# Two attention layers over sorted windows and a feed forward: the last stages kept in SBUF as tiles of quarters and channels, the first layer's output turned on chip for the next gather

### What is the reference?

```python
# B, C, N = 16, 32, 512; ctx holds coordinates; f is layernorm(x) over N
inds = [window_inds(argsort(key)) for key in keys(coords)]      # 4 sort orders, windows of 10
def layer(f, W_lin, W_conv, perm):
    x = concat([f, gather(f, inds) - f])[..., perm]             # (points, 10, 4 heads x 64)
    attn = softmax(x x^T / sqrt(32)) x                          # within each window of 10
    h = W_conv (attn W_lin^T + b_lin)
    return lrelu(instance_norm(h, over points and window)).max(over window)
feats1 = layer(feats, W_lin1, W_conv1, perm1)                   # 32 channels
feats2 = layer(feats1^T, W_lin2, W_conv2, perm2)                # 64 channels
h3 = einsum('oc,bcn->bon', W_conv3, concat([feats, feats1, feats2]))
x1 = x + lrelu(instance_norm(h3, over n))
q = layernorm(x1)                                               # over the 512 positions of a row
x2 = x1 + q + softmax_over_batches(q_l q_l^T / sqrt(32)) q_l    # one 16 x 16 attention per position l
g, u = layernorm(x2) @ gate^T, layernorm(x2) @ up^T
return x2 + (silu(g) * u) @ down^T
```

### What was edited?

The closing step of the first layer bends each pair of batches on its own, stores them in two halves, and also turns them on chip with TensorE and splits them into the three bf16 parts in `by_point`; the orders of the first two batches are loaded during that step. The second gather no longer loads or turns feature rows. In both gathers the scaling of the weights moves from ahead of the first one-hot tile into the loop over the batches, at batches 2, 4 and 6. The second layer's attention aggregates the statistics of a pair when that pair is done. The closing step of the second layer, the mixing and the batch attention become one block, `finish_on_chip`: the products of mixing are formed directly as tiles of 4 quarters x 32 channels, with the two halves of the features in two accumulating matmuls; mean and variance of a row are joined from its quarters by a matmul with an averaging matrix; the mask is added to the scores in PSUM by a matmul; the stage copy moves to ScalarE and `x1 + queries` to GpSimd; the message's sum of step i-1 stands inside step i. The feed forward reads `x2_quarters` in SBUF, again joins quarter statistics, and loads x2 in row layout from DRAM only for the last sum. `mapped` and `by_point` share `room`; `vectors`, the first orders and `x2_quarters` share another tile. `close_layer` loses its store for the second layer, and `mix_features` and `batch_attention` are gone.

```diff
+def load_orders(engine, g, tile, b, loaded):
+    orders = g["orders"]
+    engine.dma_start(tile, bass.AP(orders.tensor, orders.offset + b * N, [[0, P], [B * N, METHODS], [1, N]])).then_inc(loaded, 16)
...
+            for b in range(early, B):
+                if b - ORDERS >= early:
                     sp.wait_ge(hot_ready, 4 * (b - ORDERS + 1))
-                load_orders(b)
+                load_orders(sp, g, ordered[:, b % ORDERS], b, order_in[b % ORDERS])
                 if b == ORDERS:
                     for piece in range(2 * HEADS):
                         load_centre(sp, g, layer, centre, 0, piece, centre_in)
...
-                dve.wait_ge(order_in[b % ORDERS], 16 * (b // ORDERS + 1))
+                if b >= early:
+                    dve.wait_ge(order_in[b % ORDERS], 16 * ((b - early) // ORDERS + 1 if b % ORDERS < early else b // ORDERS + 1))
                 for c in range(4):
-                    vec.tensor_scalar(hot[:, b % 2, c], ordered[:, b % ORDERS], g["point"][:, c:c + 1], None,
+                    vec.tensor_scalar(hot[:, b % 2, c], orders_of(b), g["point"][:, c:c + 1], None,
                                       ALU.is_equal).then_inc(hot_ready, 1)
...
+            def find_top():
+                vec.memset(ones_row, 1.0)
+                link(vec.tensor_scalar(w_low[:], both[:], -1.0, None, ALU.mult))
+                link(vec.tensor_tensor(w_scaled[:], both[:], w_low[:], ALU.max))
+                vec.tensor_reduce(w_top[:], w_scaled[:].rearrange("p n o -> p (n o)"), AX_X, ALU.max).then_inc(w_top_ready, 1)
+            def spread_top():
+                dve.wait_ge(top_turned, 1)
+                vec.tensor_reduce(top[:], scale[0:1, 0:P], AX_X, ALU.max).then_inc(top_ready, 1)
...
+            for b in range(B):
                 make_hot(b)
+                if b == 2:
+                    find_top()
+                if b == 4:
+                    spread_top()
+                if b == 6:
+                    scale_weights()
                 if b == 5:
                     dve.wait_ge(rows_ready, 2)
...
             for b in range(1, B):
                 one_batch(b)
+                if b == 2:
+                    pe.wait_ge(w_top_ready, 1)
+                    nc.tensor.transpose(scale[0:1, 0:P], w_top[:], g["ident"][:]).then_inc(top_turned, 1)
+                if b == 4:
+                    pe.wait_ge(top_ready, 1)
+                    nc.tensor.matmul(scale[:, P:P + 1], ones_row, top[:], start=True, stop=True).then_inc(top_spread, 1)
                 to_heads_of(b - 1)
...
+                if b == 8:
...
+                if layer == 1 and u == UNITS - 1 and pair + 1 < PAIRS:
+                    dve.wait_ge(closed, n + 3)
+                    for gh in range(GH):
+                        vec.bn_aggr(strip_stats[:, pair, gh, :], hstats[:, pair, gh].rearrange("p u s -> p (u s)"))
...
+            for t in range(RT):
+                for r in range(2):
+                    pe.wait_ge(relu_ready, 2 * t + r + 1)
+                    for k in range(2):
+                        ins = nc.tensor.transpose(turned[:, t, k, r, :], hmax[:, 2 * t + r, 0, k * P:(k + 1) * P], g["ident"][:])
+                ins.then_inc(turned_ready, 1)
...
+                if t < RT:
+                    act.wait_ge(turned_ready, t + 1)
+                    for half in range(2):
+                        nc.scalar.activation(part_half(part_of(by_point, 0, t), half), turned_half(t, half), ACT.Copy)\
+                            .then_inc(high_ready, 1)
+                if t >= 1:
+                    act.wait_ge(left_ready, 2 * t)
+                    nc.scalar.activation(part_of(by_point, 1, t - 1), rest[:, t - 1], ACT.Copy).then_inc(middle_ready, 1)
+        @block.gpsimd
+        def _(pool):
+            for t in range(RT):
+                pool.wait_ge(middle_ready, t + 1)
+                nc.gpsimd.tensor_tensor(part_of(by_point, 2, t), rest[:, t], part_of(by_point, 1, t), ALU.subtract)
...
+            def bend(pair):
+                dve.wait_ge(normed_ready, pair + 1)
+                vec.scalar_tensor_tensor(hmax[:, pair], hmax[:, pair], 0.2, hmax[:, pair], ALU.mult, ALU.max)\
+                    .then_inc(relu_ready, 1)
+            def take_left(t):
+                dve.wait_ge(high_ready, 2 * t + 2)
+                for half in range(2):
+                    vec.tensor_tensor(part_half(rest[:, t], half), turned_half(t, half),
+                                      part_half(part_of(by_point, 0, t), half), ALU.subtract).then_inc(left_ready, 1)
...
+                vec.tensor_scalar(hmax[:, pair, 0], hmax[:, pair, 0], shift[:, pair, 0:1], rstd[:, pair, 0:1],
+                                  ALU.subtract, ALU.mult).then_inc(normed_ready, 1)
+                if pair >= 1:
+                    bend(pair - 1)
+                if pair >= 4 and pair % 2 == 0:
+                    take_left(pair // 2 - 2)
+            bend(PAIRS - 1)
+            for t in range(2, RT):
+                take_left(t)
...
+            for b in range(2):
+                load_orders(sp, g, g["first_orders"][:, b], b, orders_in)
...
+            for pairs in (slice(0, PAIRS // 2), slice(PAIRS // 2, PAIRS)):
+                sp.wait_ge(relu_ready, pairs.stop)
+                for strip in range(STRIPS):
+                    batch, half = strip // 2, strip % 2
+                    sp.dma_start(by_pair[batch][C:C + O, pairs, half * STRIP:(half + 1) * STRIP],
+                                 hmax[strip * O:(strip + 1) * O, pairs, 0, :]).then_inc(stored, 16)
+            sp.wait_ge(orders_in, 32)
+            sp.wait_ge(stored, 32 * STRIPS)
...
+def finish_on_chip(nc, g, hmax, hstats, strip_stats, sorted_rows):
...
+            for copy in range(2):
+                sp.dma_start(w_mix[:, :, copy, :], g["w_mix"].rearrange("o (k f) -> o k f", k=2)).then_inc(w_in, 16)
+            for t in range(FOUR):
+                some = g["feats"][t * BPT:(t + 1) * BPT, 0:64].rearrange("b f n -> f b n")
+                for half in range(2):
+                    sp.dma_start(first[64 * half:64 * half + 64, t * BPT:(t + 1) * BPT, :],
+                                 some[:, :, half * STRIP:(half + 1) * STRIP]).then_inc(first_in[t], 16)
+        @block.gpsimd
+        def _(pool):
+            pool.wait_ge(queries_ready, 1)
+            for t in range(FOUR):
+                nc.gpsimd.tensor_tensor(of_four(base, t), of_four(x1, t), of_four(queries, t), ALU.add).then_inc(base_ready, 1)
...
+            pe.wait_ge(w_in, 32)
+            for kind in range(2):
+                nc.tensor.transpose(misc[:, kind * C:(kind + 1) * C], w_mix[:, kind].rearrange("o d f -> o (d f)"),
+                                    g["ident"][0:C, 0:C])
+            mm(misc[:, P:2 * P], g["average"][0][:], g["average"][1][:], start=True, stop=True).then_inc(w_turned, 1)
+            pe.wait_ge(aggregated, 1)
+            mm(of_batches[0], g["average"][layer][:], strip_stats[:, :, :, 0], start=True, stop=True).then_inc(mean_done, 1)
+            pe.wait_ge(spread_ready, 1)
+            mm(of_batches[1], g["average"][layer][:], strip_stats[:, :, :, 1], start=True, stop=True).then_inc(var_done, 1)
...
+            for t in range(FOUR):
+                pe.wait_ge(first_in[t], 32)
+                for k in range(4):
+                    rows, at = slice(k // 2 * 64, k // 2 * 64 + 64), k % 2 * QL
+                    mm(products[k * C:(k + 1) * C, t, :], w_first[rows], first[rows, 4 * t:4 * t + 4, at:at + QL],
+                       start=True, stop=False, skip_group_check=True)
+            for t in range(FOUR):
+                pe.wait_ge(relu_ready, 2 * t + 2)
+                for k in range(4):
+                    rows, at = slice(k // 2 * 64, k // 2 * 64 + 64), k % 2 * QL
+                    ins = mm(products[k * C:(k + 1) * C, t, :], w_last[rows], hmax[rows, 2 * t:2 * t + 2, :, at:at + QL],
+                             start=False, stop=True, skip_group_check=True)
                 ins.then_inc(products_ready, 1)
...
+                for b in range(4 * t, 4 * t + 4):
+                    ins = vec.bn_stats(parts[:, b, :], tile[:, b, :])
+                link(ins)
+                for b in range(4 * t, 4 * t + 4):
+                    ins = vec.bn_aggr(quarter_stats[:, b, :], parts[:, b, :])
+                return ins
+            def join_quarters(time, after):
+                after.then_inc(q_aggregated, 1)
+                dve.wait_ge(q_mean_done, time + 1)
+                link(vec.tensor_copy(q_mean[:], sums[:, 2 + 2 * time]))
+                link(vec.tensor_tensor(q_work[:, 0], quarter_stats[:, :, 0], q_mean[:], ALU.subtract))
+                link(vec.tensor_tensor(q_work[:, 0], q_work[:, 0], q_work[:, 0], ALU.mult))
+                vec.tensor_tensor(quarter_stats[:, :, 1], quarter_stats[:, :, 1], q_work[:, 0], ALU.add).then_inc(q_spread, 1)
+                dve.wait_ge(q_var_done, time + 1)
```

(99 more changed lines are left out.)

461 lines of the change are left out of this document (179 added, 282 removed).

### What did one profiled run look like?

One profiled execution on the slowest core, in us unless ns is written; L12 is line 12 of the kernel. 1 busy time (PEld: TensorE's weight loads), 2 busy tenths in 40 slices (PEclk: granted clock), 3 DMA queues, 4 the chain that ended last, 5 costly groups with the idle time before them and its releaser, 6 DMA issues. The chain is left out here.

```text
span 1473.0 us, 112189 instructions
## 1 busy us (share of the span) xinstructions
PE 1132.8 (77%) x50971; PEld 821.6 (56%) x50971; DVE 1022.2 (69%) x2494; ACT 715.7 (49%) x1407; POOL 744.7 (51%) x615
## 2 busy tenths in 40 slices
PE   3400598999999999189699999999999961142998
PEld 3300235677777776143588888888888850031443
DVE  7999687999999999576466665656656653463341
ACT  5610134666666666033576776767767740011330
POOL 4020016999999998021577777677777720000120
PEclk9755699999999999589799999999999985555999
DMA  7410662222232222364455555555555524402001
GB/s 223 142 29 4 139 121 55 71 73 71 73 76 73 73 68 49 66 163 118 101 138 141 143 136 146 136 143 144 136 145 136 136 50 151 107 4 57 1 0 29
DMA packets 101890, 142.33 MB, mean 97 GB/s; under 512 B 20124, under 2 KB 89368, under 8 KB 101784
## 3 DMA queue, kind: packets, MB, share of 16 engines
q1 hardware_dynamic: 91320, 118.08, 32.4%
q10 hardware_dynamic: 7936, 12.02, 3.8%
q0 software_dynamic: 2528, 11.01, 2.3%
HBM read 46.85 MB, written 7.41 MB: 37 GB/s over the span
## 5 line engine op out<-in xcount | busy, mean ns | idle before, releaser
L1026 POOL TENSOR_TENSOR probs<-exps,point_inv 128x480 f32<-128x480 f32 x352 | 358.6, 1039 | 178.2 <-DVE point_inv L1277 140.6
L971 POOL TENSOR_TENSOR vectors<-sorted_rows,centre 128x960 f16<-128x960 f32 x170 | 322.0, 1894 | 0.3
L1050 ACT ACTIVATE mapped<-ps_mapped 128x512 f32<-128x512 f32 x352 | 206.7, 595 | 87.9 <-PE ps_mapped L1163 86.8
L1195 PE MATMUL outs<-probsT,mapped 128*32 128x30 f32 x16896 | 229.6, 198 | 11.8 <-issue 10.7
L1057 ACT ACTIVATE probsT<-ps_probsT 128x512 f32<-128x512 f32 x352 | 189.9, 590 | 64.6 <-PE ps_probsT L1173 63.9
L1195 PEld LDWEIGHTS outs<-probsT,mapped 128*32 128x32 f32 x16896 | 198.3, 110 | 37.5 <-issue 28.9
L1173 PE MATMUL ps_probsT<-ident,probs 128*128 128x128 f32 x1408 | 192.2, 280 | 27.7 <-issue 24.5
L1264 DVE TENSOR_REDUCE row_max<-scores 128x32 f32<-128x320 f32 x176 | 84.9, 482 | 182.2 <-PE scores L1141 181.9
L1141 PE MATMUL scores<-by_head,apart_points 128*30 128x40 f16 x16896 | 189.4, 186 | 9.8 <-issue 6.2
L1141 PEld LDWEIGHTS scores<-by_head,apart_points 128*30 128x30 f16 x16896 | 165.2, 92 | 37.9 <-issue 14.0
L1173 PEld LDWEIGHTS ps_probsT<-ident,probs 128*128 128x128 f32 x1408 | 153.6, 143 | 40.7 <-issue 32.1
(11 more groups left out here) (288 smaller groups left out, 1374.5 us busy)
## 6 DMA issues: line engine op xcount, KB each, us to landing
by_head<-vectors SPq DMA_DIRECT2D x704, 60.0 KB, 5.1
twice<-vectors SPq DMA_DIRECT2D x258, 120.0 KB
ordered<-orders_scratch SPq DMA_DIRECT2D x32, 512.0 KB, 9.0
twice<-vectors ACTq DMA_DIRECT2D x94, 120.0 KB, 2.3
centre<-feats_scratch SPq DMA_DIRECT2D x128, 64.0 KB
mixed<-feats_scratch SPq DMA_DIRECT2D x4, 1024.0 KB, 8.9
sorted_rows<-in_L_ffn_down_wq POOLq DMA_DIRECT2D x4, 896.0 KB, 4.8
sorted_rows<-in_L_ffn_gate_wq POOLq DMA_DIRECT2D x4, 768.0 KB, 6.0
```

The lines of the kernel that those rows point to most:

```text
L971: ins = eng.tensor_tensor(vectors[:, n % VSLOTS].rearrange("p (s c j) -> p s c j", s=STRIPS, j=WIN), unit_rows(sorted_rows, n), unit_centr ...
L1026: gp.tensor_tensor(probs[:, n % 2, groups, 0:BLK].rearrange("p b (q j) -> p b q j", q=TRI), exps[:, n % 2, groups].unsqueeze(2).broadcast_ ...
L1050: sc.activation(mapped[:, n % 2, k * PER_MAP:(k + 1) * PER_MAP, :], ps_mapped[k % 2][:].rearrange("p (b o) -> p b o", o=O), ACT.Copy).then ...
L1195: ins = mm(outs[slot][go * O + oh * C:go * O + (oh + 1) * C, gh * DATA + e * BLK:gh * DATA + (e + 1) * BLK], mapped[:, slot, strip * SUBS ...
```

### What were the times without the change?

| | |
|---|---|
| time, median of 3 runs (range) | 1473.49 us (1470.64 to 1474.97) |
| the profiled execution's own time | 1474.81 us |
| its span in the profile | 1473.0 us |
| mean granted TensorE clock | 0.884 |
| PE busy | 1132.8 us (77%) |
| VectorE (DVE) busy | 1022.2 us (69%) |
| ScalarE (ACT) busy | 715.7 us (49%) |
| GpSimd (POOL) busy | 744.7 us (51%) |
| DMA | 142.33 MB, mean 97 GB/s |

### Faster or slower?

The edit saved 2.8% of the run time.

| | before | changed |
|---|---|---|
| median time | 1474.23 us (1470.64 to 1475.97, 4 runs) | 1431.82 us (1431.38 to 1433.96, 4 runs) |
| span of the profiled execution | 1473.0 us | 1430.1 us |
| mean granted TensorE clock | 0.884 | 0.897 |

The ratio is 0.9718 with a 95% interval of 0.9697 to 0.9739: 42 us faster. The forecast was 1419 us, 1405 to 1433.

What follows compares the result with a forecast made beforehand. Window attention, paced by matmuls, takes almost all the time; the change acts at three seams where TensorE waits on VectorE and DRAM. 29 + 4 + 11 + 12 - 2 = 54 us saved, 1473.5 to 1419 us, range 1405 to 1433.

Steps and rivals of the forecast that it cites:

- Mixing: Last relu to first stage copy, 59.7 us: staying on chip was estimated at 30.5 us, so 29 us saved.
- The last closing step: Second layer's last relu ends at the same moment; fifteen or so aggregations leaving (5.13 us) are replaced by mixing-weight wait.
- Feed forward's start: 14.61 us wait and 2.29 us add go; 1.3 us block change and 4.6 us more work come: 11 us saved.
- Between the layers: Second gather's first matmul from 633.9 to near 619.6 us; scaling inside the loop gives 2 us back; 12 us saved.
- Aggregations inside the window attention and the first layer's later weights: Seven aggregations inside the attention, and the first layer's later weights, cost 2 us.
- The strongest way to a slower time: Aggregations and moved mapped tile hold up the ring, 0.35 us for each of 176 units, 62 us: 1481 us; slower 0.02.
- The step that failed: Masking pass, stage copy, most of message's sum leave VectorE's chain; scores for step i+2 wait on message; 4 us saved.

### Why was the prediction right in direction and 13 us too fast?

**The main cause.** The kernel went from 1474.2 to 1431.8 us because waits for DRAM left the path between stages. From the second layer's last relu to the first stage copy of the batch attention (the copy that puts its queries in TensorE's order) the trace of the kernel before has 18.0 us from the relu's end to the first mixing product (store, block change, load) and 14.2 us for the queries to be stored and loaded in another layout, 32.2 us; the changed kernel has neither, and 4.8 us more of computing, so the stretch went from 59.7 to 32.3 us. With one round trip of the queries put back, all arithmetic unchanged, that stretch took 46.5 us, 14.2 more, and the kernel 14.3 us more by the ratios to the kernel before, uncertain by 5 to 6. The message ahead of the feed forward is the third: its wait of 14.61 us became 0.74. Only the queries' round trip was put back; the other two are read from the timelines.

**Mixing, 29 us forecast, 27.4 measured.** The step held. Three terms of its sum were small: normalising sixteen tiles of 128 columns took 5.19 us out of PSUM where 4 were forecast and 4.19 us for the queries where 2.5 were forecast, and relu, sum and second statistics took 10.6 us where 8.9 were forecast. Three were large: 4.8 us for the first statistics instead of 5.5, 3.8 for each joining of quarters instead of 4.5, and the 0.6 us for the stage copy lie behind the stretch. Before, four tiles of 512 took 2.96 and 1.92 us to normalise. If the time grows evenly with the width, that is, for the queries, 0.26 us apiece at 128 columns and 0.48 at 512, an estimate of 0.19 us in each that doesn't depend on the width, and 0.32 and 0.74 out of PSUM give about as much. The Trainium skill's page "Perfetto Trace Analysis", section "DVE / Act Engine Instruction (TENSOR_ADD, Activation, etc)", has it that VectorE and ScalarE lose a fixed time on each instruction on SBUF, which weighs most on small operands. The trace agrees for the queries, which are read from and written to SBUF.

**The last closing step, no change forecast, 1.0 us lost.** The forecast said that the fifteen or so aggregations that leave would be replaced by a wait for the mixing weights, and they were: fourteen of sixteen left, the aggregation fell from 5.13 to 0.77 us, and TensorE then waited until 1202.42 us for `w_mix`, so that normalising began 10.45 us after the first aggregation for 9.71. Normalising and relu by pair of batches took the rest, 10.07 us for 9.72.

**Feed forward's start, 11 us forecast, 10.2 measured.** The step held, with one term left out. 14.61 us of waiting and 2.29 us of adding went. Against them stand 0.74 us for the new block where 1.3 were forecast, 3.8 us more for quarter statistics and their joining where 4.6 were forecast, and 2.1 us more from the start of normalising to the first matmul, which the forecast put at nothing: the sixteen narrower tiles took 4.20 us to normalise, the four wide ones 1.91.

**Between the layers, 12 us forecast, 10.4 measured.** The first product came at 617.8 us for 633.9, 16.1 earlier where 14.3 were forecast, and 5.7 of that were given back before the second layer's first row maximum, where 2 were forecast. With the first two orders loaded late, the first product was 8.0 us later but the row maximum only 3.7, and the kernel took 5.0 us more by the ratio of times. With the weights scaled ahead of the loop again, the first product was 5.3 us later and the row maximum not at all, and the ratio to the kernel before was 0.9715 for 0.9718. So later scaling was worth nothing here, early orders about 4 us, and what is left of the gain, some 6 us, belongs to turning the rows on chip; that last share is by subtraction, no kernel ran with it alone undone. The turning added nothing to the first layer's closing step: from its first aggregation to the gather's first VectorE work it took 19.3 us in both kernels, as it stands beside the relu and its store. The batches that follow wait for their own orders (2.65, 0.20, 1.82 and 1.72 us in the changed kernel).

**Aggregations inside the window attention and the first layer's later weights, 2 us loss forecast.** No loss can be seen. The second layer's window attention took 506.3 us for 507.7, in a stretch that varied between 506.0 and 510.0 us over kernels that share it, and the first layer's first row maximum came at 233.3 us for 232.7, and at 233.0 with the weights scaled first. The strongest way to a slower time, a ring of units slowed by 0.35 us apiece by the aggregations and by the other place of its tile, didn't happen.

**The step that failed: the batch attention, 4 us gain forecast, 6.4 us lost.** The forecast shortened VectorE's chain, and that part came true: VectorE's busy time in the stage fell from 24.3 to 19.2 us. It left out TensorE, on which VectorE came to wait. The 6.4 us add up so:

- Up to VectorE's first work on scores, 2.2 us more (5.5 for 3.3): 1.7 for the mask matmuls ahead of the first scores, 0.5 for the stage copy on ScalarE.
- In VectorE's waits for the four weighings (softmax weights times values), 10.4 us more (17.9 for 7.5).
- In the rest of VectorE's chain, 6.2 us less.

The waits for the weighings grew for two reasons.

- The mask as matmuls is 1.9 to 2.1 us of TensorE in each step, and stands, with the scores (the products of queries with queries), behind the message's sum. In the third step the softmax weights were ready at 1277.63 us and the weighing started at 1279.28, when the scores had ended; 1.40 and 1.65 us passed so in two steps, against 0.15 us in the kernel before.
- With transposes, mask, scores and weighing now close together, TensorE stood still inside the weighings. Three gaps of 2.24, 2.56 and 2.09 us stand there, 127 to 128 matmuls apart, each ending 2.2 to 2.8 us after a 16 KB packet of the instruction queue, and nothing else releases them. With 64 unrelated transposes inserted long before, the same loop had its gaps exactly 64 matmuls earlier, those that remained were 1.3 to 1.7 us, the last was gone, and the stage took 40.1 us for 43.8. With the mask on VectorE a gap of 1.18 us was left at one matmul; with the last message's sum moved ahead of the maximum as well, which puts the scores further from the weighing, it fell to 0.42 us. The reading that fits all of this is that TensorE ran through its instructions faster than they arrived.

With the mask back on VectorE, both shrank together, and the stage took 37.4 us for 43.8, the kernel 5.8 us less by the ratios, uncertain by 5; that is the kernel before's 37.4 again, not the gain forecast, and gaps of 1.18 and 1.15 us were still in it. How the 10.4 us divide between mask and gaps isn't settled: the gaps in the changed kernel come to 6.9 us, but their length depends on how close the mask brings the matmuls together.

The Trainium skill's page "Runtime: NRT & Kernel Launch", section "Instruction fetch mechanics", says that an engine's instructions are refilled in blocks of 16 KiB, 256 instructions, and that the cost of crossing a block is mostly hidden. The trace agrees on the block: a matmul here is a weight load and a matmul, and 128 of them stand between gaps. On the cost it differs, and the measurement decides: in this stage crossings cost up to 2.56 us.

**The range.** 1405 to 1433 held 1431.8, at its upper edge. Without the batch attention's miss of 10.4 us the sum would have been within 1 us of the forecast, and that is partly luck: the other stages fell short of it by 5.0 us in all, and the window attention and the stretches at both ends made up 4.2, of which 3.4 lie in the window attention, whose time varied by 4 us between kernels that share it.

### What carries over to other kernels?

Count a store and load between two stages as the whole of its chain, here 14 us for 1 MB with its waits, and take it out by choosing the layout in which the next stage works, even at the price of smaller tiles and more VectorE work. When work is moved to an engine that is idle on average, look at that engine in that stage and its order: a mask that cost 0.69 us on VectorE cost 1.9 us on TensorE and then held up the matmuls behind it. Starting a pipeline earlier is worth only what its next loads allow; the next thing to try here is to move the loads of the third and fourth batch too, which no run did.

### What did the runs show of the hardware that was not expected?

- Small matmuls can outrun the delivery of their instructions. 32x32 matmuls at 12 ns apiece, at a granted clock of 0.50 (1.2 GHz), used up 128 matmuls in about 1.5 us; a packet that was seen 2.2 to 2.8 us before the end of a gap was, by its place, the next block. The kernel before issues the same 256 small matmuls in each step and had two gaps, of 0.92 and 0.34 us, up to its first weighing and none in its last three, where the waits for VectorE lie between scores and weighing (3.1 us in the second and third steps).
- Such gaps depend on the position of a block's end, so that 64 transposes added elsewhere changed a stage by 3.7 us. A difference of a few us between two versions of a loop like this one may be that and nothing else.
- What requests a packet is open: in the last weighing the packet came at 1289.5 us, after a wait of 5.24 us in which TensorE had used only 26 matmuls of its block.
